# Attention probabilities turned by VectorE blocks and HBM transfers in place of TensorE transposes

### Which function is being tuned?

```python
x = x + _L0_cond_ref(x, 1, ...)                   # adds a row per sequence, then layer norm
x1 = _ln(x) * (1.0 + scale1) + shift1
q, k, v = split(x1 @ qkv_w + qkv_b)               # 16 heads of 128
attn = softmax(einsum('bthd,bshd->bhts', q, k) * 128 ** -0.5)
attn_out = einsum('bhts,bshd->bthd', attn, v)     # sums over s, the free axis of attn
x = x + gate1 * (attn_out @ out_w + out_b)
x2 = _ln(x) * (1.0 + scale2) + shift2
h = gelu(x2 @ ffn_w1 + ffn_b1)
x = x + gate2 * (h @ ffn_w2 + ffn_b2)
```

### Which lines change?

The 16 transposes of a head on TensorE go. VectorE transposes each scaled 128x512 tile of probabilities in blocks of 32x32 into a new buffer X (one buffer, for a whole head). Four transfers store X to p_mid in HBM in pieces of 128 values (512 bytes), and four transfers bring it back to rawT with the blocks in place. ScalarE takes the high part of rawT and GpSimd, no longer VectorE, the low part. The product D runs three heads behind the scores (LAG). The scores get four PSUM banks instead of two; the probability buffer shrinks from four tiles to three. So that the blocks fit, the tokens of a sequence lie in another order in SBUF (turned_rows). The loops over the middle two groups are written out. The weight splits, the transfers of xT (now in quarters) and the normalisation steps are placed anew in the lists.

```diff
+SQ = 32
+LAG = 3
+SLOTS_P = 3
+    for n in range(HG, NH):
+        g, b, h = head(n)
+        steps += [("K", n), ("Q", n)]
+        if clump(n):
+            y, vv = clump_tiles(n)
+            if n < NH - 1:
+                steps += y[:1] + s(n) + y[1:] + vv
...
+            steps += d(n - LAG)
...
+        else:
...
+            steps += d(n - LAG) + s(n)
...
+    put(DVE_EXTRA, ("S", _n, 1), ("inv", _n, 0))
+    put(DVE_EXTRA, ("S", _n, 2), ("inv", _n, 1), ("turn", _n, 0))
+    put(DVE_EXTRA, ("S", _n, 3), ("inv", _n, 2), ("turn", _n, 1))
+    put(DVE_EXTRA, _next[0], ("inv", _n, 3), ("turn", _n, 2))
+    put(DVE_EXTRA, _next[1], ("turn", _n, 3))
...
+        p_mid = nc.dram_tensor("p_mid", (2, S // SQ, SQ, TT, P), F32, kind="Internal").ap()
...
+        x_turned = X[:, :].rearrange("p (s i c) -> p s i c", s=S // SQ, i=TT)
+        x_out = X[:, :].rearrange("p (s e) -> p s e", s=S // SQ)
...
+            def send_out(n):
+                sp.wait_ge(turned, TT * n + TT)
+                for q in range(TT):
+                    sp.dma_start(p_mid[n % 2, :, :, q, :].rearrange("s k e -> k s e"),
+                                 x_out[SQ * q:SQ * q + SQ]).then_inc(p_stored, 16)
+            def bring_back(n):
+                sp.wait_ge(p_stored, 16 * TT * (n + 1))
+                for j in range(TT):
+                    if n:
+                        sp.wait_ge(c_lo, TT * (n - 1) + j + 1)
+                    sp.dma_start(rawT[:, j, :], p_mid[n % 2, TT * j:TT * j + TT].rearrange("s k q e -> (s k) (q e)")) \
+                        .then_inc(p_loaded[j], 16)
...
+            for n in range(1, NH):
+                send_out(n - 1)
+                others(n)
...
+                bring_back(n - 1)
...
+            def low_part(n, j):
+                pool.wait_ge(c_hi, TT * n + j + 1)
+                nc.gpsimd.tensor_tensor(probT[:, LO, j, :], rawT[:, j, :], f(probT[:, HI, j, :]),
+                                        ALU.subtract).then_inc(c_lo, 1)
...
+                        low_part(n - 2, t)
+                        normalise(n, t)
...
+                elif kind == "cut":
+                    j = tile[2]
+                    act.wait_ge(p_loaded[j], 16 * (n + 1))
...
+                    nc.scalar.copy(probT[:, HI, j, :], rawT[:, j, :]).then_inc(c_hi, 1)
...
+                elif kind == "turn":
+                    t = tile[2]
+                    at = TT * n + t
+                    dve.wait_ge(norm_done, at + 1)
+                    if t == 0 and n:
+                        dve.wait_ge(p_stored, 16 * TT * n)
+                    v.transpose(x_turned[:, :, t, :], prob[:, at % SLOTS_P, :].rearrange("p (s c) -> p s c", c=SQ)) \
+                        .then_inc(turned, 1)
...
-                    elif kind == "C":
-                        j = s[2]
...
-                        for t in range(TT):
-                            last = tr(ps_c[:, (TT * n + j) % 2, P * t:P * t + P], prob[:, t, P * j:P * j + P],
-                                      ident[:, :])
-                        last.then_inc(c_done, 1)
...
+                    if n:
+                        pe.wait_ge(exp_done, TT * (n - 1) + t + 1)
+                    product(ps_s[:, t, :], lambda a, k: QK[:, 0, a, P * t:P * t + P],
+                            lambda c, k: QK[:, 1, c, :], 0, 1, 1, q_lo).then_inc(s_done, 1)
...
+                    pe.wait_ge(c_lo, TT * n + j + 1)
+                    last = product(bank, lambda a, k: V[:, a, k, P * h:P * h + P],
+                                   lambda c, k: probT[:, c, k, :], j, j + 1, TT)
```

More of the change, by code:

```diff
@@ L31 @@
 SLOTS = B * HG
[L34 to L48, removed]
-        else:
[L51 to L62, removed]
@@ L65, in mlp_order, with head, clump, clump_tiles @@
[L65 to L72, removed]
+NH = G * SLOTS
+LAG = 3
+SLOTS_P = 3
+def head(n):
+    return n // SLOTS, n % SLOTS // HG, n % HG
+def clump(n):
+    return n % HG == HG - 1 and n > HG
+def clump_tiles(n):
+    g, b, _ = head(n)
+    og, ob = (g, b - 1) if b else (g - 1, B - 1)
+    return [("Y", og, ob, i) for i in range(TT)], [("V", g, b, j) for j in range(TT)]
+def pe_order():
+    def x(stage, b, k0=0, k1=KT):
+        return [("X", stage, b, k) for k in range(k0, k1)]
+    def s(n):
+        return [("S", n, t) for t in range(TT)]
+    def d(n):
+        return [("D", n, j) for j in range(TT)]
+    def v(j):
+        return [("V", 0, 0, j)]
+    steps = x(0, 0)
+    steps += [("K", 0)] + v(0) + v(1) + [("Q", 0)] + v(2) + s(0)
+    steps += [("K", 1), ("Q", 1)] + v(3) + s(1)
+    steps += [("K", 2), ("Q", 2)] + s(2)
+    steps += [("K", 3), ("Q", 3)] + x(0, 1) + d(0) + s(3)
+    for n in range(HG, NH):
[6 more added lines that the diff above has]
+            else:
+                steps += vv[:1] + s(n) + vv[1:] + y
+            steps += d(n - LAG)
+            if g == 0 and b < B - 1:
+                steps += x(0, b + 1)
+        else:
+            if n in (NH - 4, NH - 3):
+                steps += x(1, 0, 2 * (n - NH + 4), 2 * (n - NH + 4) + 2)
+            steps += d(n - LAG) + s(n)
+    def hh(u, j0=0, j1=4):
+        return [("H", u, j) for j in range(j0, j1)]
@@ L92, in after @@
     return out
[L95 to L126, removed]
@@ L129 @@
[L129 to L143, removed]
@@ L146, in hi_base @@
[L146 to L169, removed]
-    for _i in range(TT):
-        FIRST_EXTRA.setdefault(("O", HG * _p + 1), []).append(("hat", _b, _i))
@@ L174 @@
-LAST_EXTRA = {}
-for _b in range(2):
-    _n = HG * (_b + 1)
+ORDER = pe_order()
+DONE, STARTED = [], []
+for _s in ORDER:
+    _tile = ("O", _s[1]) if _s[0] == "D" else _s
+    if _tile not in STARTED:
+        STARTED.append(_tile)
+    if _s[0] != "D" or _s[2] == TT - 1:
+        DONE.append(_tile)
+M_KINDS = "XKQVOYZ"
+M_STARTED = [t for t in STARTED if t[0] in M_KINDS]
+AT = {t: n for n, t in enumerate(t for t in DONE if t[0] in M_KINDS)}
+HI_AT = {t: n for n, t in enumerate(t for t in DONE if t[0] in "XKQVO")}
@@ new lines, with put @@
+BANK = {t: n % 4 for n, t in enumerate(M_STARTED)}
+NEED = {t: AT[M_STARTED[n - 4]] + 1 for n, t in enumerate(M_STARTED) if n >= 4}
+def put(extra, tile, *items):
+    extra.setdefault(tile, []).extend(items)
+ACT_EXTRA, DVE_EXTRA = {}, {}
+for _n in range(NH):
+    _d = ("O", _n - 1)
+    if _n == 0:
+        put(ACT_EXTRA, ("S", 2, 3), *[("cut", 0, j) for j in range(TT)])
+    elif _n + 2 < NH and not clump(_n + 2):
+        put(ACT_EXTRA, _d, ("cut", _n, 0), ("cut", _n, 1))
+        put(ACT_EXTRA, ("S", _n + 2, 0), ("cut", _n, 2))
+        put(ACT_EXTRA, ("S", _n + 2, 1), ("cut", _n, 3))
+    else:
+        put(ACT_EXTRA, _d, *[("cut", _n, j) for j in range(TT)])
+    _y, _v = clump_tiles(_n) if clump(_n) else (None, None)
+    _next = (("K", _n + 1), ("Q", _n + 1)) if not clump(_n) else _v[1:3] if _n == NH - 1 else _y[1:3]
+    put(DVE_EXTRA, ("S", _n, 1), ("inv", _n, 0))
[3 more added lines that the diff above has]
+    put(DVE_EXTRA, _next[1], ("turn", _n, 3))
@@ new lines, in put_stage0 @@
+def put_stage0(b, sums, affs, hats):
+    for _i in range(TT):
+        put(DVE_EXTRA, sums[_i], ("sum", b, _i))
+        put(DVE_EXTRA, affs[_i], ("aff", b, _i), ("mom", b, _i))
+        put(DVE_EXTRA, hats[_i], ("hat0", b, _i))
+put_stage0(1, [("V", 0, 0, 0), ("V", 0, 0, 1), ("Q", 0), ("V", 0, 0, 2)],
+           [("K", 1), ("Q", 1), ("V", 0, 0, 3), ("K", 2)], [("Q", 2)] * 4)
+for _b in (2, 3):
+    _n = HG * _b
+    _y, _v = clump_tiles(_n - 1)
+    put_stage0(_b, [("K", _n - 4), ("Q", _n - 4), ("K", _n - 3), ("Q", _n - 3)],
+               _y[1:] + _v[:1], [_v[1], _v[1], _v[2], _v[2]])
@@ L177 @@
+for _b in (0, 1):
+    _n = NH - SLOTS + HG * (_b + 1)
+    _, _v = clump_tiles(_n + 3)
     for _i in range(TT):
[L178 to L180 removed]
+        put(DVE_EXTRA, _v[_i], ("res", _b, _i))
+        put(DVE_EXTRA, (("K", _n + 5), ("Q", _n + 5), ("K", _n + 6), ("Q", _n + 6))[_i], ("hat1", _b, _i))
 for _i in range(TT):
[L182 to L184 removed]
@@ L185 @@
-MLP_EXTRA[("Z", 1, 3)] = [("hat", 3, _i) for _i in range(TT)]
+    put(DVE_EXTRA, ("H", 1, _i), ("res", 2, _i))
+    put(DVE_EXTRA, ("Z", 1, _i // 2), ("hat1", 2, _i))
+    put(DVE_EXTRA, (("Z", 1, 2), ("Z", 1, 3), ("H", 2, 0), ("H", 2, 1))[_i], ("res", 3, _i))
+    put(DVE_EXTRA, ("Z", 2, _i // 2), ("hat1", 3, _i))
 def build(nc, x, cond, rms_w, Wk, Wo, gamma, beta, ada_w, ada_b, qkv_w, qkv_b, out_w, out_b,
@@ L256, in build, with hid @@
         QK = sb("QK", [P, 2, 2, S], F32R)
-        hid = [V, probT]
+        rawT = sb("rawT", [P, TT, S])
+        hid0 = W[:, MK]
         cond_sb = proj[0:B, :]
-        ps_s = ctx.enter_context(nc.psum_tensor("ps_s", [P, 2, 512], F32))
-        ps_c = ctx.enter_context(nc.psum_tensor("ps_c", [P, 2, 512], F32))
+        def hid(u):
+            return hid0 if u == 0 else (probT, V)[u % 2]
+        ps_s = ctx.enter_context(nc.psum_tensor("ps_s", [P, 4, 512], F32))
         ps_m = ctx.enter_context(nc.psum_tensor("ps_m", [P, 4, 512], F32))
```

(176 more changed lines are left out.)

650 lines of the change are left out of this document (252 added, 398 removed).

### What did one profiled run look like?

How to read it: one execution, slowest core, us unless ns; L and a number is a source line. 1 busy time by engine, 2 the same in 40 slices (tenths; PEclk the granted TensorE clock), 3 DMA queues, 4 the chain that set the end, 5 groups by cost and what they waited for, 6 DMA issues and landing times.

```text
span 1643.6 us, 20359 instructions
## 1 busy us (share of the span) xinstructions
PE 1592.6 (97%) x7438; PEld 1279.1 (78%) x7438; DVE 902.0 (55%) x1589; ACT 573.8 (35%) x1166; POOL 433.8 (26%) x535
## 2 busy tenths in 40 slices
PE   5889999999999999999999999999999999999998
PEld 2277878788788888888888888887877888888887
DVE  5677767644545454455546455556656673434356
ACT  1136353533535353344435334433426231111110
POOL 3732222243412123422102342312223232303000
PEclk9899999999999999999999999999999999999999
DMA  9323030402111010202101020202013367333232
GB/s 336 123 79 109 1 109 27 154 26 103 43 36 52 1 52 26 100 6 78 51 1 52 27 78 26 90 9 101 1 58 103 103 249 276 128 128 128 103 115 102
DMA packets 33497, 139.27 MB, mean 85 GB/s; under 512 B 2400, under 2 KB 2464, under 8 KB 26728
## 3 DMA queue, kind: packets, MB, share of 16 engines
q1 hardware_dynamic: 33392, 137.91, 23.5%
HBM read 108.49 MB, written 29.42 MB: 84 GB/s over the span
## 4 chain that ended last, share of the span: by engine, by line
PE 84%; DVE 7%; ACT 4%; POOL 2%; issue 2%; DMA 1%; SPq 0%; POOLq 0%; DVEq 0%
PE ps_m L1149 57%; PE ps_s L1149 15%; PE ps_c L1238 6%; PE ps_c L1149 5%; ACT prob L798 1%; ACT ps_m L764 1%; DVE raw L841 1%; DVE neg_max L1014 1%; ACT xT L753 1%; POOL prob L674 1%; DVE stats L893 1%; DVE acc L927 1%; DVE xT L965 0%; ACT probT L804 0%; DVE raw L924 0%
## 5 line engine op out<-in xcount | busy, mean ns | idle before, releaser
L1149 PE MATMUL ps_m<-xT,W 128*128 128x512 f32 x1536 | 394.2, 399 | 2.4 <-DVE xT L965 1.8
L674 POOL TENSOR_SCALAR prob<-prob,row_inv 128x512 f32<-128x512 f32 x256 | 177.3, 697 | 704.0 <-DVE row_inv L961 704.0
L1149 PEld LDWEIGHTS ps_m<-xT,W 128*128 128x128 f32 x1536 | 278.8, 188 | 57.8 <-DVE xT L965 4.6
L798 ACT ACTIVATE prob<-ps_s,neg_max 128x512 f32<-128x512 f32 x256 | 174.7, 686 | 314.0 <-DVE neg_max L1014 314.0
L1149 PE MATMUL ps_m<-probT,V 128*128 128x512 f32 x768 | 210.7, 397 | 0.0
L1149 PE MATMUL ps_s<-QK 128*128 128x512 f32 x768 | 203.5, 399 | 7.1 <-ACT prob L798 5.5
L1014 DVE TENSOR_REDUCE neg_max<-ps_s 128x1 f32<-128x512 f32 x256 | 170.8, 686 | 53.6 <-PE ps_s L1149 53.3
L1023 DVE TENSOR_TENSOR probT<-ps_c,probT 128x512 fp32r<-128x512 f32 x256 | 169.4, 684 | 51.3 <-ACT probT L804 51.2
L1149 PEld LDWEIGHTS ps_s<-QK 128*128 128x128 f32 x768 | 137.9, 188 | 54.2 <-ACT prob L798 20.3
L1149 PE MATMUL ps_m<-W,xT 128*128 128x512 f32 x768 | 179.5, 391 | 0.0
L1149 PE MATMUL ps_m<-W,O 128*128 128x512 f32 x768 | 178.4, 390 | 0.0
(11 more groups left out here) (143 smaller groups left out, 1497.8 us busy)
## 6 DMA issues: line engine op xcount, KB each, us to landing
xT<-xT_mid SPq DMA_DIRECT2D x24, 2048.0 KB, 7.9
xT_mid<-xT SPq DMA_DIRECT2D x8, 2048.0 KB, 7.3
raw<-in_L_cond_qkv_w SPq DMA_DIRECT2D x12, 1024.0 KB, 6.1
raw<-in_L_cond_ffn_w SPq DMA_DIRECT2D x8, 1024.0 KB, 6.1
acc<-in_x SPq DMA_DIRECT2D x4, 1024.0 KB, 8.1
ada_raw<-in_L_cond_ada_w SPq DMA_DIRECT2D x4, 1024.0 KB, 11.4
raw<-in_L_cond_out_w SPq DMA_DIRECT2D x4, 1024.0 KB, 5.0
x_mid<-acc SPq DMA_DIRECT2D x4, 1024.0 KB, 5.3
```

The costliest lines, as they stand in the source:

```text
L674: nc.gpsimd.tensor_scalar(prob[:, t, :], prob[:, t, :], row_inv[:, t:t + 1], 1.0, ALU.mult, ALU.mult).then_inc(norm_done, 1)
L798: nc.scalar.activation(prob[:, t, :], ps_s[:, (TT * n + t) % 2, :], ACT.Exp, bias=neg_max[:, t:t + 1], accum_out=row_sum[:, t:t + 1]).then ...
L1149: last = mm(out_ap, stationary(a, k), moving(c, k), start=(k == 0 and n == 0), stop=(k == last_k - 1 and n == len(PAIRS) - 1))
```

### How fast was the old version?

| | before |
|---|---|
| time, median of 3 runs (lowest to highest) | 1646.25 us (1646.15 to 1646.53) |
| profiled execution: its own time / span | 1645.32 us / 1643.6 us |
| TensorE matmul busy | 1592.6 us (97%), 7438 instructions |
| TensorE weight load busy | 1279.1 us (78%) |
| VectorE / ScalarE / GpSimd busy | 902.0 us (55%) / 573.8 us (35%) / 433.8 us (26%) |
| DMA | 139.27 MB in 33497 packets, 85 GB/s on average |
| chain that ended last | PE 84%, DVE 7%, ACT 4%, POOL 2%, issue 2%, DMA 1% |

### Faster or slower?

The edit cost 4.3% of the run time.

| | before | after |
|---|---|---|
| time, median (lowest to highest) | 1646.39 us (1646.15 to 1647.02) | 1717.46 us (1714.68 to 1718.23) |
| ratio, 95% interval | | 1.0428 (1.041 to 1.0446) |
| profiled execution: span | 1643.6 us | 1713.0 us |
| TensorE matmul busy | 1592.6 us (97%) | 1522.5 us (89%) |
| mean granted TensorE clock | 0.995 | 0.961 |

The account below looks back on a forecast made before the run. The prediction took TensorE, 97% busy, as the limit, with the single buffer X as the new one: 1646 us less 120 for transposes plus 60 of stall gives about 1586 us, range 1515 to 1705.

Parts of the forecast that it names:

- The transposes: TensorE's transposes of the probabilities, 1.8 us of each head; removing them was to return 110 to 120 us over 64 heads.
- The block transpose: VectorE's new operation in place of its 0.69 us subtraction, taken as about 0.7 us too.
- GpSimd's part: The subtraction moved to GpSimd, 1.3 us beside its 0.7 us scaling: 8 us for four tiles, fitting in an 11 us head.
- the single buffer X: The new limit: a head's first transpose waits until the store of the head before has landed.
- a cycle of 14 to 15 us: The chain through X per head, against a head of 11 us; three heads of four are short, the fourth catches up.
- from the first to the last transpose: Within a head, two products of TensorE and eight VectorE operations of 0.7 us: 6 to 7 us.
- the store: Storing X in 512-byte pieces, estimated at 7 to 8 us, where 1 MB stores took 3.9 to 5.3 us.
- Its stall: The stall left by the cycle through X, about 4 us per four heads, 16 times: 60 us.
- the sum: The whole kernel's time: 1646 less 120 plus 60, about 1586 us.
- the load back, the cut on ScalarE and the low part on GpSimd: Steps after the store: load back and ScalarE's cut about in time, three heads behind; GpSimd's work fits in a head.
- The rival that was named: Store over 10 us or block transposes stretched by GpSimd: cycle 18 us, stall about 12 us per four heads; slower 0.30.

### Why was the prediction wrong?

**What was right.** The transposes took about what the forecast said, 110 to 120 us: of the 73.2 us for four heads before, products fill 65.3 us (24 tiles of 12, at 2.72 us) and transposes the other 7.9 us, 126 us over 64 heads. (Per head that is 2.0 us. The forecast had 1.8, from 12.9 less 11.17 us, which is 1.7; 48 products in a row recur every 10.9 us.) The block transpose took 0.698 us (forecast 0.7), GpSimd's part 1.30 us (1.3), and the single buffer X did become the limit of the middle. There the forecast had a cycle of 14 to 15 us, and it was 12.5 to 13.1 us: 5.4 us from the first to the last transpose (forecast 6 to 7) and 7.1 to 7.8 us for the store (7 to 8). Its stall came out at 5.1 us per four heads (70.4 against 65.3 us), where the forecast said 4. Middle heads gained 2.8 us per four, so 16 times this would have ended near 1600 us.

**The step that failed** is the sum: 1646 less 120 plus 60 us, with the 60 us taken as one stall of the steady state, 16 times. It treated the whole kernel as its middle. TensorE's idle time rose by 139 us, not 60, and its products themselves became slower, by about 56 us, for which the sum had no term. The forecast also took the load back, the cut on ScalarE and the low part on GpSimd as coming in time, and TensorE waited 25.9 us for these low parts (22 times, up to 4.0 us). The middle 32 heads became 23.4 us faster; put right for products that moved from one stage to the next, the first 16 heads became 41 us slower, the last 16 about 2 us slower, and the MLP 51 us slower. None of these edges was looked at.

**The main cause of the measured outcome** is that the way through HBM, with its one buffer, and the new order of the fixed lists around it put waits in front of TensorE that cost more than its transposes had. TensorE lost about 126 us of work and got 139 us more idle time and 56 us of slower products (busy time fell by 70 instead of 126 us), which is the net 69 us of the two spans. The new idle time is five waits: for VectorE's low parts of Q and K 41.9 us, for its low parts of V 34.1 us, for the second MLP weight 26.6 us, for GpSimd's low parts of the probabilities 25.9 us and for VectorE's xT 14.8 us, 143 us against 4 us before. Three causes were tested apart, all against 1717.5 us:

1. X, which holds the transposed blocks until they are stored, is one buffer. With two of them for 31 of the 64 heads (the second taken from a part of the result), the kernel took 1683.5 us, 34 us less, 28 us of it in the middle heads. With the stores in long contiguous pieces instead (which leaves the blocks out of place), the wait for X fell from 7.3 to 6.2 us by the medians of the middle heads, and a single run took 1666.5 us, 51 us less.
2. The load of the second MLP weight comes late in SyncE's list, behind the last heads' transfers, and TensorE stood still for 26.6 us. With this load moved up, right behind the last head's stores, that wait was 7.2 us and the kernel took 1691.9 us, 25.5 us less.
3. The normalisation steps stand in VectorE's list next to the block transposes, in the first and last heads. With them thinned to 8 of 512 columns, which leaves most of their work out, a single run took 1683.8 us, 34 us less. The kernel before has these steps too and was not run with thin ones, so this is not the cost of their new place alone.

With 1 (two buffers) and 2 together it took 1664.4 us, with all three 1637.1 us, 0.5% under the kernel before but with less work. So the causes are separate for the most part, and no single one explains the loss.

A fourth stands in the traces and was not tested: the new order puts the product D right behind the four tiles of V, where the output projection stood between them before. TensorE then waits at least 1.45 us for VectorE's low part of the last tile, 14 times, 20 us in all, and the 20.4 us stayed with all three edits in.

**The low clock** was in no term of the forecast. Before, the mean granted clock was 0.995. After, it was 0.91 over the first 16 heads and 0.58 from 1320 to 1340 us, inside and just behind the MLP's first hole, while the middle, whose stalls are short, kept 1.00:

```profile
1300.00:1320.00 20.00, 5.09 (x12) 2.64 (x12) 7.01 (x8) 5.71 (x11) 5.97 (x4) 0.65 0.60 209
1320.00:1340.00 20.00, 6.12 (x21) 4.97 (x22) 0.69 (x1) 0.00 (x0) 12.44 (x12) 0.58 0.64 226
1340.00:1360.00 20.00, 20.00 (x90) 16.58 (x89) 9.82 (x17) 2.07 (x3) 2.31 (x2) 1.00 0.24 52
```

These are windows of the kernel after, with TensorE's busy time first after the length and the granted clock third from the end: it falls while TensorE idles and is back at full level once the products run without a break. The 12 products behind a 6.5 us wait took 5.46 us where an unbroken dozen takes 2.88. The levels are 1.2 and 2.4 GHz. The Trainium skill, "TensorE: Matmul & The Clock Gate", Part 1: The HAM clock gate, says that the chip halves the clock of an idle array; the trace agrees, with 0.58 in that window. So such a wait was paid twice here. By the clock records of the traces, TensorE was busy for 85 us at the lower level, against 11 us before. At half speed that makes about 37 of the 56 us of slower products, an estimate. Another 10 us lie in the middle heads at a granted clock of 1.00 (busy 533.5 us, where 2306 products at 0.227 us take 523.5), and what made those was not found.

**The rival that was named** had nearly the right time, 1715 us, by the wrong mechanism. It asked for a store of over 10 us or block transposes stretched by GpSimd, and so for a cycle of 18 us. No store took over 8.0 us from issue to landing, no transpose of the 256 over 0.714 us, and the cycle was 12.7 us. That its number came close is chance.

**What stays open.** Of the first 16 heads' loss, thinning the steps gave back 21 us and longer pieces 12 us. The transposes of x now stand right in front of the K and Q that need them, and TensorE waits 6.5 us there twice (until 249.8 and until 339.2 us, for VectorE's xT); that this order costs what it seems to was only read from the trace, and not tried. The same holds for about 30 us of the MLP. Nor was the doubled DMA traffic tested by itself (273 MB against 139): the loads of MLP weights landed after 8.8 us instead of 6.1 and those of Q, K and V after 8.4 instead of 6.1, by the medians, and what that adds to the waits is not known.

### What carries over to other kernels?

When work is moved off the limiting engine through a new chain, compare the chain's cycle with that engine's pace: only the excess costs, but it costs each time. Here a second buffer took off 3.5 of the 5.1 us that four heads lost, and 1.1 us off the cycle took off 2.9. Then read off what the new order puts side by side (a product right behind the tile whose low part it needs), and walk through the beginning, the end and every change of stage separately, because a fixed list that gains entries delays whatever stands behind them, such as a weight load that used to be early. Price each wait of several microseconds on TensorE with the products at half clock behind it.

### What did the runs show of the hardware that was not expected?

SyncE's issue of the stores is a real part of the wait. Four stores of 256 KB in 512-byte pieces kept it busy for 3.5 us by the median (3.4 us at the least), nearly half of the 7.3 us from the last transpose to the next head's first. The Trainium skill, "DMA: Bandwidth & Descriptors", Specifications, gives 512 bytes as the least size for line rate. The trace agrees for the most part: with long pieces a store landed after 4.1 us instead of 4.6. The issue of four fell from 3.5 to 2.8 us by the medians.

VectorE's block transpose was not slowed by GpSimd at work beside it, but its copies and subtractions within SBUF were. Timeline of the kernel after, where GpSimd's low parts run from 1300.31 to 1306.28 us:

```profile
1300.31 5.97 POOL L707 TENSOR_TENSOR probT<-rawT,probT 128x512 fp32r<-128x512 f32 x4 [11.75 <-ACT probT L852]
...
1303.50 1.65 DVE L1064 TENSOR_TENSOR W<-X,W 128x512 fp32r<-128x512 f32 x1
1305.07 1.50 DVE L1062 CAST W<-X 128x512 fp32r<-128x512 f32 x1
1306.60 0.69 DVE L1064 TENSOR_TENSOR W<-X,W 128x512 fp32r<-128x512 f32 x1
```

The cast takes 0.43 us and the subtraction 0.69 us when GpSimd is idle, and here 1.50 and 1.65 us, while the four operations of GpSimd took 5.97 us, where four in a row take 5.03 us elsewhere (from 1206.24 us). The 256 transposes stayed between 0.686 and 0.714 us throughout; 31 of them ran beside such a low part for most of their time and took 0.69 to 0.71 us.
